# The output bias of two attention layers: from an addition to the residual on GpSimd to a one-row matmul on TensorE

## What was changed

GpSimd's addition of the bias to `x` is left out, with its semaphore. Instead each of the two output tiles of a sequence gets one matmul more, which closes the accumulation: a row of 128 ones as stationary operand, the bias as a moving row of 128. The bias is loaded as one row and no longer spread over 128 partitions.

```diff
@@ wide_attention, gpsimd: turn(b, more) @@
-                xs = g.x[:, bass.ds(TPB * b, TPB), :]
-                e.tensor_tensor(xs, xs, bcast(bo[:, :].unsqueeze(1), [P, TPB, D]), ALU.add).then_inc(m.x_biased, 1)
                 for c in range(C):
                     for u in range(UNITS):
...
@@ wide_attention, tensor: joined(b) @@
                 for i in range(TPB):
                     out = work[i][:, 0:D]
                     for c in range(C):
-                        last = e.matmul(out, oT[:, c, i * P:(i + 1) * P], wo[:, c, :], start=c == 0, stop=c == C - 1)
-                    last.then_inc(m.y_ready, 1)
+                        e.matmul(out, oT[:, c, i * P:(i + 1) * P], wo[:, c, :], start=c == 0, stop=False)
+                    e.matmul(out, g.ones[0:1, 0:P], bo[:, :], start=False, stop=True).then_inc(m.y_ready, 1)
...
@@ wide_attention, vector: update(b) @@
                 for i in range(TPB):
-                    if i == 0:
-                        e.wait_ge(m.x_biased, b + 1)
                     e.wait_ge(m.y_ready, TPB * b + i + 1)
...
@@ build: wide_weights @@
-            bo = loaded(f"l{l}_bo", [P, D], rows(f"L{l}_xattn_bo"))
+            bo = loaded(f"l{l}_bo", [1, D], row(f"L{l}_xattn_bo"))
```

More of the change, by code:

```diff
@@ L1291, in wide_attention @@
                     "k_lo_ready", "v_projected", "v_kept", "scores_ready", "max_ready", "exp_ready", "rinv_ready",
-                    "prob_ready", "turned", "pT_kept_dve", "pT_kept_act", "o_ready", "o_kept", "y_ready", "x_biased", "x_updated"])
+                    "prob_ready", "turned", "pT_kept_dve", "pT_kept_act", "o_ready", "o_kept", "y_ready", "x_updated"])
         block = s.block()
```

## What the kernel has to compute

```python
def _L3_xattn_ref(hidden_states, encoder_hidden_states, Wq, Wk, Wv, Wo, bo):
    HEADS = 16
    DIM_HEAD = 64
    ...
    scores = jnp.einsum('bhsd,bhkd->bhsk', q, k) * scale
    probs = jax.nn.softmax(scores, axis=-1)
    out = jnp.einsum('bhsk,bhkd->bhsd', probs, v)
    out = out.transpose(0, 2, 1, 3).reshape(B, S, H * Dh)
    out = out @ Wo + bo
    return out
...
    x = x + _L2_xattn_ref(_layernorm(x, axis=-1), ctx_768, ...)
    x = x + _L2_ffn_ref(_layernorm(x, axis=-1), ...)
    x = x + _L3_xattn_ref(_layernorm(x, axis=-1), ctx_768, ...)
```

## Where the time went without the edit

| | |
|---|---|
| median of 3 runs | 1798.18 us (1796.28 to 1801.38) |
| the profiled execution | 1798.18 us, span 1796.4 us |
| PE busy | 1477.7 us, 82% of the span |
| PEld busy | 1039.8 us, 58% |
| DVE busy | 1029.0 us, 57% |
| ACT busy | 922.0 us, 51% |
| POOL busy | 625.1 us, 35% |

### Its profile

The page is one execution under the profiler, slowest core; times in us unless marked ns, Lnnn a source line. Parts: engine busy times, 40 slices in busy tenths (PEclk is TensorE's granted clock), DMA queues, the critical chain, the costliest instruction groups (busy, mean ns, idle before and its releaser), DMA issues. The chain is left out here.

```text
span 1796.4 us, 30684 instructions
## 1 busy us (share of the span) xinstructions
PE 1477.7 (82%) x9883; PEld 1039.8 (58%) x9883; DVE 1029.0 (57%) x2398; ACT 922.0 (51%) x1894; POOL 625.1 (35%) x631
## 2 busy tenths in 40 slices
PE   3999964896368637599999978949999999999975
PEld 2444424795135426467777646736777777777754
DVE  2566636336566553466666565666666666666651
ACT  1677750432555453166665533316566666666632
POOL 3344423000000001255665430035564555565531
PEclk8799985998579958799999988969999999999997
DMA  4400000000000002000000000000000000000002
GB/s 146 95 1 0 1 1 1 1 0 24 0 0 1 0 23 60 12 1 1 0 0 0 1 1 1 0 1 1 1 1 0 0 0 0 0 0 0 1 1 71
DMA packets 29303, 20.08 MB, mean 11 GB/s; under 512 B 9188, under 2 KB 26284, under 8 KB 29228
## 3 DMA queue, kind: packets, MB, share of 16 engines
q1 hardware_dynamic: 29228, 19.13, 3.9%
HBM read 18.07 MB, written 1.05 MB: 11 GB/s over the span
## 5 line engine op out<-in xcount | busy, mean ns | idle before, releaser
L1330 POOL TENSOR_TENSOR l3a_prob<-l3a_prob,l3a_rinv 128x512 f32<-128x512 f32 x256 | 260.8, 1040 | 236.3 <-DVE l3a_rinv L1535 230.7
L1476 ACT ACTIVATE l3a_prob<-l3a_scores_ps,l3a_nmax 128x512 f32<-128x512 f32 x256 | 173.2, 683 | 130.7 <-DVE l3a_nmax L1529 130.7
L1529 DVE TENSOR_REDUCE l3a_nmax<-l3a_scores_ps 128x2 f32<-128x1024 f32 x128 | 151.0, 1220 | 86.7 <-PE l3a_scores_ps L1374 86.6
L739 ACT ACTIVATE l0a_prob<-l0a_scores_ps,l0a_k_scale 128x1024 f32<-128x1024 f32 x128 | 141.6, 1114 | 54.8 <-PE l0a_scores_ps L645 54.6
L1330 POOL TENSOR_TENSOR l2a_prob<-l2a_prob,l2a_rinv 128x512 f32<-128x512 f32 x128 | 130.3, 1040 | 110.6 <-DVE l2a_rinv L1535 109.5
L1383 PE MATMUL l3a_turned_ps<-const,l3a_prob 128*128 128x128 f32 x1024 | 156.2, 275 | 3.1 <-DVE l3a_probT L1541 1.1
L1383 PEld LDWEIGHTS l3a_turned_ps<-const,l3a_prob 128*128 128x128 f32 x1024 | 118.0, 141 | 26.7 <-DVE l3a_probT L1541 11.9
L1394 PE MATMUL l3a_work_ps<-l3a_probT,l3a_v 128*64 128x256 f32 x1024 | 124.6, 385 | 1.6 <-ACT l3a_probT L1483 0.9
L1476 ACT ACTIVATE l2a_prob<-l2a_scores_ps,l2a_nmax 128x512 f32<-128x512 f32 x128 | 86.6, 683 | 66.2 <-DVE l2a_nmax L1529 66.2
L1541 DVE COPY l3a_probT<-l3a_turned_ps 128x512 f32<-128x512 f32 x128 | 87.8, 686 | 56.0 <-PE l3a_turned_ps L1383 56.0
L1529 DVE TENSOR_REDUCE l2a_nmax<-l2a_scores_ps 128x2 f32<-128x1024 f32 x64 | 75.5, 1220 | 40.8 <-PE l2a_scores_ps L1374 40.7
(11 more groups left out here) (599 smaller groups left out, 3679.5 us busy)
## 6 DMA issues: line engine op xcount, KB each, us to landing
l1f_w<-in_L_ffn_w SPq DMA_DIRECT2D x16, 256.0 KB, 2.9
l3f_experts_w<-in_L_ffn_W SPq DMA_DIRECT2D x32, 64.0 KB, 1.9
ctx_rows<-in_ctx SPq DMA_DIRECT2D x1, 1536.0 KB, 7.0
w_l_w<-in_L_ffn_W SPq DMA_DIRECT2D x1, 1024.0 KB
out_x<-x_tokens SPq DMA_DIRECT2D x1, 1024.0 KB, 4.5
w_l_wq<-in_L_xattn_Wq SPq DMA_DIRECT2D x1, 512.0 KB
w_l_wo<-in_L_xattn_Wo SPq DMA_DIRECT2D x1, 512.0 KB
l1a_raw_f<-in_L_xattn_W_f SPq DMA_DIRECT2D x1, 512.0 KB, 4.2
```

The source lines that it names most:

```text
L739: e.activation(prob[n % 4][:, :], sc[n % 2][:, :], ACT.Exp, scale=kscale[:, n % KT:n % KT + 1]).then_inc(m.prob_ready, 1)
L1330: e.tensor_tensor(prob[n][:, :], prob[n][:, :], bcast(rinv[:, n:n + 1], [P, S]), ALU.mult).then_inc(m.prob_ready, 1)
L1476: e.activation(prob[at][:, :], bank(u), ACT.Exp, bias=nmax[:, at:at + 1], accum_out=rsum[:, at:at + 1]).then_inc(m.exp_ready, 1)
L1529: e.tensor_reduce(nmax[:, at:at + 2], sps[:, i * 1024:(i + 1) * 1024].rearrange("p (h k) -> p h k", h=2), AX.X, ALU.max, negate=True).then ...
```

## A guess before measuring

TensorE was taken to bound both attentions: 2 x 0.234 + 3 x 0.18 = 1.01 us a sequence, 16.1 us in all, about 1 us of it possibly lost in waits, giving 1813 us (0.8% slower), range 1804 to 1818 us.

## On the chip

The kernel now needs 0.91% more time.

| | before | after |
|---|---|---|
| median | 1800.06 us (1796.28 to 1803.83, 6 runs) | 1815.76 us (1813.41 to 1818.69, 6 runs) |
| the profiled execution, its span | 1798.18 us, 1796.4 us | 1818.85 us, 1817.1 us |
| PE busy | 1477.7 us | 1499.8 us |
| POOL busy | 625.1 us | 615.5 us |

The changed kernel is slower by 0.91%: the ratio is 1.0091, with a 95% interval of 1.0074 to 1.0107, or 13 to 19 us.

The account below looks back on a forecast made before the run.

Parts of the forecast that it names:

- What bounds the stages: In the two attentions TensorE sets the pace, busy 59.52 of 60 us in L3, so matmuls added there lengthen the stages.
- What GpSimd gives back: In both attentions, removing GpSimd's bias addition, 0.73 us a sequence, gives about nothing, since GpSimd then still waits 2.68 us.
- the price of a change: On TensorE around the one-row bias matmuls, each change of row shape costs 0.18 us, with three new ones a sequence.
- The step that missed: In the attentions, some of the added 16.1 us may fall into TensorE's few waits, about 1 us.
- The strongest counter-case: One-row matmuls load and stream beneath their neighbours and context-split waits take up the rest: 1799 us; within 0.3% had chance 0.06.
- Its milder form: On TensorE, 32 more matmuls at 0.234 us without the cost of a change: 7.5 us more, 1806 us, still slower.

## Afterwards

### Why the prediction was right, and where a term was off

**What bounds the stages.** The prediction said that TensorE sets the pace of the two attentions and that whatever is added to it lengthens them. This held. PE is busy 59.52 of 60 us in a stretch of L3 before the change, and 1.02 us more on it per sequence made the distance between the output projections of two sequences longer by about as much: on the mean of six, from 65.46 to 66.51 us in L3 and from 33.33 to 34.35 us in L2. With GpSimd's addition taken out and nothing in its place it was 65.51 and 33.34 us, so the matmuls themselves account for about 1.01 us of it in each layer.

**What GpSimd gives back.** The prediction gave GpSimd's 0.73 us per sequence no worth, since GpSimd still waits 2.68 us for the next reciprocals behind it. With that addition taken out and nothing in its place the two stages took 279.72 and 538.04 us, against 279.62 and 537.55 us before, and the whole kernel 1802.07 us against 1803.07 us, a ratio of 0.9987 whose interval (0.9973 to 1.0001) holds 1.

**The main cause.** The kernel became 15.7 us slower (1815.76 us in place of 1800.06) because two one-row matmuls a sequence were put on TensorE, the engine that has almost no gaps, and for each of 16 sequences they cost 1.02 us there. The cost has two parts. The matmuls themselves cost 0.45 us: the same bias done with 128-row matmuls made the output projection of a sequence in L3, up to the next scores, 4.19 us long in place of 3.74. The other 0.57 us are the three new changes of the row shape, 128 rows to one, back to 128, and to one again. The change to the 64-row scores was there before. With both one-row matmuls side by side only one change is new: the stretch was 4.37 us, against 4.76 us with them apart, and the kernel took 1811.91 us, 0.47% more than before in place of 0.91%.

What a change does to TensorE's order is seen when its matmuls and weight loads around the first bias are laid side by side, in the kernel with the one-row matmuls. Matmuls:

```profile
1369.85 0.50 PE L1401 MATMUL l3a_work_ps<-w_l_wo,l3a_oT 128*128 128x128 f32 x3
1370.27 0.48 PE L1402 MATMUL l3a_work_ps<-w_l_bo,ones 1*128 1x128 f32 x2
1370.69 0.49 PE L1401 MATMUL l3a_work_ps<-w_l_wo,l3a_oT 128*128 128x128 f32 x2
```

Weight loads:

```profile
1369.62 0.53 PEld L1401 LDWEIGHTS l3a_work_ps<-w_l_wo,l3a_oT 128*128 128x128 f32 x4
1370.27 0.29 PEld L1402 LDWEIGHTS l3a_work_ps<-w_l_bo,ones 1*128 1x128 f32 x2
1370.69 0.41 PEld L1401 LDWEIGHTS l3a_work_ps<-w_l_wo,l3a_oT 128*128 128x128 f32 x3
```

In the stream of the projection the loads run about 0.1 us ahead of the matmuls that use them. At each change the next load isn't ahead: it starts together with its matmul, at 1370.27 and again at 1370.69. By the unrounded starts, the two records that follow a change start 0.205 and 0.214 us behind the one before them instead of 0.112, so a change costs 0.09 + 0.10 = 0.19 us. With the bias in 128-row matmuls the loads stay ahead: there the first bias matmul starts at 1360.78 and its load at 1360.67.

```profile
1360.34 0.42 PEld L1402 LDWEIGHTS l3a_work_ps<-w_l_wo,l3a_oT 128*128 128x128 f32 x3
1360.67 0.30 PEld L1403 LDWEIGHTS l3a_work_ps<-w_l_bo,part 128*128 128x128 f32 x2
```

The late second record comes with a late load, and not only at a change. The first projection matmul stands behind 128-row transposes, so no row count changes, but after the engine's idle time its load starts only 0.03 us ahead of it (1368.29 and 1368.32), and the second record follows 0.184 us later instead of 0.112.

```profile
1368.29 1.86 PEld L1401 LDWEIGHTS l3a_work_ps<-w_l_wo,l3a_oT 128*128 128x128 f32 x16 [0.50 <-issue]
```

The Trainium skill, "TensorEngine Tiling (Array Packing)", section "Key Properties", says that changing the tiling mode drains TensorE. The trace fits this if a change from 128 rows to one is such a change of mode: no weight load runs ahead over it, and it costs 0.19 us. That it is one was not tested on its own. Not every other row count is a change: in L3 a matmul of 96 rows is followed by one of 128 without a gap, and the load of the second, at 1364.32, is well ahead of its matmul.

```profile
1364.09 0.39 PE L1349 MATMUL l3a_work_ps<-l3a_c_hi,l3h_wk_lo 96*128 96x512 f32 x1
1364.32 0.39 PE L1350 MATMUL l3a_work_ps<-l3a_c_lo,l3h_wk_hi 96*128 96x512 f32 x1
1364.55 0.60 PE L1381 MATMUL l3a_turned_ps<-const,l3a_prob 128*128 128x128 f32 x4
```

```profile
1364.32 0.59 PEld L1381 LDWEIGHTS l3a_turned_ps<-const,l3a_prob 128*128 128x128 f32 x4
```

These starts are 0.23 us apart, which is the pace of the 512-column matmuls. The runs show the price of a change, and that a load which isn't ahead goes with it; what holds the load back inside the engine they don't show.

**The sizes.** The prediction put a sequence at 1.01 us, two matmuls at 0.234 us and three changes at 0.18 us; 1.02 was measured. The terms were off in opposite directions. It had divided 3.74 us by 16 matmuls, but that stretch also holds the late second record (0.07 us) and the change to the scores (0.09 us); the projection alone goes at 0.224 us a matmul. The price of a change was the 0.42 us from one kind of matmul to the other less 0.234 us, which is 0.186 and was written as 0.18; less 0.224 it is 0.19. So each matmul was put 0.01 us too dear and each change 0.01 us too cheap, and that the sum came out within 0.01 us is partly luck. The prediction took the price from a layer where one-row and 128-row matmuls alternate, and the same 0.42 us appeared here.

**The step that missed.** The prediction let about 1 us of its 16.1 fall into TensorE's waits. None did, within 0.01 us a sequence: the projection was 1.02 us longer in every sequence, and the distance from one to the next grew with it. The wait in which it might have gone, TensorE's for GpSimd's split of the context, came to 4.9 us in each layer before and 5.0 us after. The two stages grew by 17.3 us, 1 us more than the 16.3 of the projections, most of it at a slightly lower granted clock at their start. The forecast of 1813 us is 15 us above the median it started from, and the medians lie 15.7 us apart. With an interval of 13 to 19 us they can't tell 15 from 16.3; this step is judged by the trace.

**The strongest counter-case** was that the one-row matmuls run beneath their neighbours and the waits for the context split take up the rest. The first half is refuted by the projection, 4.76 us long in place of 3.74, and the second by those waits, which didn't shrink. Its milder form, the price of the matmuls alone (forecast 1806 us, 7.5 us more than before), is what the bias in 128-row matmuls gives: 7.1 us by the projections of 16 sequences, and 1808.12 us beside 1803.07 us of the kernel before.

### What to carry to other kernels

Before moving work from an engine with slack to TensorE, look whether TensorE has gaps in that stage; here 0.73 us hidden on GpSimd became 1.02 us in the open. Count not only the matmuls that come in but the changes of row shape on both sides of them, at 0.19 us each here: a one-row matmul between 128-row ones takes 0.42 us from its start to the next one's, and with the change on its other side it adds 0.61 us (0.22 + 2 x 0.19), where a full one of the same columns adds 0.22 us. If such a matmul must be there, put those of one shape side by side (0.47% slower than the kernel before, where the change as made was 0.91% slower), or fill it up to the shape of its neighbours (0.31% slower). Even then, in this kernel, the addition on GpSimd costs less.

### What the runs showed that was not expected

A matmul with 128 rows, 127 of which only repeat the first, is cheaper than one that gives the same sum with one row: 0.23 us against 0.42 us from its start to that of the next 128-row matmul. And the price isn't paid at one record but at two: after a change both the first and the second start late, by 0.09 and 0.10 us, and the third is back at the pace of 0.112 us, as the four one-row records show in the kernel that puts both bias matmuls of a sequence side by side (0.205, 0.213, 0.112, 0.111 us from the start of the one before).
